# Key and value preparation split into a projection loop and an eight-batch pipeline, with the key split moved to GpSimd

**Profiler page.** One profiled execution on the slowest core, in us unless ns is written; L12 is line 12 of the kernel. 1 busy time (PEld: TensorE's weight loads), 2 busy tenths in 40 slices (PEclk: granted clock), 3 DMA queues, 4 the chain that ended last, 5 costly groups with the idle time before them and its releaser, 6 DMA issues. The chain is left out here.

```text
span 922.4 us, 16411 instructions
## 1 busy us (share of the span) xinstructions
PE 800.8 (87%) x5812; PEld 337.0 (37%) x5820; DVE 698.3 (76%) x1393; ACT 582.1 (63%) x1144; POOL 94.7 (10%) x239
## 2 busy tenths in 40 slices
PE   2876179983498999999999999999999999955997
PEld 1544158771012333333333333333333333244444
DVE  5545578857598999999999999999999993053443
ACT  1555745444104888888888888888888889942111
POOL 3000077712000000000000000000000000000000
PEclk9989579996556999999999999999999999975999
DMA  5322000000220000000000000000000000000000
GB/s 167 108 83 67 0 1 1 0 1 2 61 50 1 14 3 16 15 1 17 15 2 16 15 11 7 14 17 2 15 17 2 15 1 2 2 0 1 11 11 23
DMA packets 19907, 18.58 MB, mean 20 GB/s; under 512 B 6904, under 2 KB 16128, under 8 KB 19840
## 3 DMA queue, kind: packets, MB, share of 16 engines
q1 hardware_dynamic: 19840, 17.70, 6.7%
HBM read 14.46 MB, written 2.62 MB: 19 GB/s over the span
## 5 line engine op out<-in xcount | busy, mean ns | idle before, releaser
L1328 DVE TENSOR_REDUCE XS<-PS 128x1 f32<-128x512 f32 (+1 forms) x832 | 498.7, 663 | 36.1 <-PE PS L1423 34.3
L1273 ACT ACTIVATE Z<-PS 128x512 f32<-128x512 f32 x832 | 429.8, 602 | 73.8 <-PE PS L1461 71.2
L1423 PE MATMUL PS<-KSall,SCR 64*128 64x512 bf16 x768 | 268.9, 403 | 14.1 <-DMA SCR<-q_parts 13.5
L1461 PE MATMUL PS<-SCR,XS 64*128 64x512 bf16 x832 | 232.1, 378 | 2.8 <-DMA SCR<-XS 2.8
L1451 PE MATMUL PS<-SCR,KSall 64*128 64x512 bf16 x832 | 234.3, 381 | 0.0
L1470 PE MATMUL PS<-Z,Vall 128*32 128x512 f32 x1664 | 221.6, 605 | 0.6 <-ACT Z L1273 0.6
L1451 PEld LDWEIGHTS PS<-SCR,KSall 64*128 64x128 bf16 x832 | 59.2, 94 | 174.8 <-ACT Z L1273 149.0
L1423 PEld LDWEIGHTS PS<-KSall,SCR 64*128 64x128 bf16 x768 | 59.0, 94 | 104.7 <-DVE XS L1328 69.7
L1461 PEld LDWEIGHTS PS<-SCR,XS 64*128 64x128 bf16 x832 | 62.3, 95 | 50.0 <-DMA SCR<-XS 3.3
L1390 POOL TENSOR_TENSOR ONall<-XS 128x32 f32<-128x32 f32 x64 | 13.3, 241 | 369.1 <-PE PS L1461 327.9
L1470 PEld LDWEIGHTS PS<-Z,Vall 128*32 128x32 f32 x1664 | 32.8, 107 | 49.7 <-ACT Z L1273 39.7
(11 more groups left out here) (220 smaller groups left out, 817.4 us busy)
## 6 DMA issues: line engine op xcount, KB each, us to landing
SCR<-in_ctx SPq DMA_DIRECT2D x8, 768.0 KB
SCR<-q_parts SPq DMA_DIRECT2D x64, 48.0 KB
q_parts<-SCR SPq DMA_DIRECT2D x48, 32.0 KB
X<-in_x SPq DMA_DIRECT2D x2, 512.0 KB, 4.8
SCR<-q_parts SPq DMA_DIRECT2D x32, 32.0 KB
out<-X SPq DMA_DIRECT2D x4, 256.0 KB, 2.3
SCR<-q_parts SPq DMA_DIRECT2D x32, 16.0 KB
SCR<-XS SPq DMA_DIRECT2D x32, 6.0 KB
```

The source lines that it names most:

```text
L1273: nc.scalar.activation(PB[(p * KT + kt) % PBUFS][:, j, :], bank(fill_bank(n)), ACT.Exp).then_inc(fill_taken, 1)
L1328: nc.vector.tensor_reduce(out, of, axis=AX.X, op=ALU.max, negate=True).then_inc(unit_taken, 1)
L1423: last = nc.tensor.matmul(bank(slot), Q[:, qt * P:(qt + 1) * P], K[:, s * 512:(s + 1) * 512], start=True, stop=True)
L1461: nc.tensor.matmul(bank(fill_bank(n)), KSR[p // 2 % 2][rows, kt * P:(kt + 1) * P], QR[p % QBUFS][rows, j // 2 * 512:(j // 2 + 1) * 512], s ...
```

**Old kernel.**

| what | value |
|---|---|
| median of three runs | 924.23 us (923.67 to 925.68) |
| the profiled execution's own time | 924.34 us |
| its span | 922.4 us |
| TensorE matmuls busy | 800.8 us, 87% |
| VectorE busy | 698.3 us, 76% |
| ScalarE busy | 582.1 us, 63% |
| GpSimd busy | 94.7 us, 10% |

**Task.**

```python
# state-space mixer, on layernorm(x)
zxbcdt = x @ W_in                      # 128 -> 644 columns: z, xs, B, C, dt
dt = softplus(zxbcdt[..., -4:] + dt_bias)
decay = exp(-exp(A_log) * dt)
cos, sin = cos(dt * inv_freq), sin(dt * inv_freq)    # used in the recurrence over 256 tokens
...
# cross attention: 16 query heads share one key head and one value head of width 8
kp = ctx @ Wk + bk                     # (8, 1601, 128) -> (8, 1601, 8)
vp = ctx @ Wv + bv
```

**Patch.** The loop body is taken apart. All sixteen projections come first, straight from the normalised tokens, and the thirteen context transposes of batch 0 stand in four groups after the last four of the eight. Then eleven steps follow: in step s TensorE turns the key stack of batch s-3, the context of batch s, the key and value rows of batch s-1, and makes the keys and values of batch s. Half of the context copies go from VectorE to ScalarE. The split into three parts and the stacking of the keys go to GpSimd. The small chain stands in pieces between the steps, and its angle tiles have memory of their own. The transposed context, the transposed tokens and the keys have two buffers each. All bodies are unrolled, with plain counts for the waits.

```diff
         XC = scr([NT, D])
-        SQ = scr([NT, D])
+        CTXT = [scr([2048]) for _ in range(2)]
         CTX = [scr([KT, D]) for _ in range(2)]
-        CTXT = scr([2048])
-        xns = scr([CH, D])
-        xnT = scr([CH, P])
+        xnT = [scr([CH, P]) for _ in range(2)]
         KVT = scr([512])
-        KF = scr([16, DK])
+        KF = [scr([16, DK]) for _ in range(2)]
         KR = scr([16, DK])
         KPt = [scr([16, DK], bf16) for _ in range(PARTS)]
         KST = scr([16, P], bf16)
-        first_top = taken[0]
-        ANG = CTX[0][:, 0:8, :].rearrange("p a b -> p (a b)").rearrange("p (n h i) -> p n h i", n=NT, h=NH)
-        TR = CTX[1][:, 0:8, :].rearrange("p a b -> p (a b)").rearrange("p (n h i) -> p n h i", n=NT, h=NH)
-        T2 = CTXT[:, 0:1024].rearrange("p (n h i) -> p n h i", n=NT, h=NH)
+        ANG, TR, T2 = [scr([NT * NH, PAIRS]).rearrange("p (n h) i -> p n h i", n=NT) for _ in range(3)]
...
-            XN, ZX, STACK, CTXB, KV = 0, (1, 2), 4, (5, 6), 7
-            BC = [bank(3)[:, 0:2 * NS + NH], bank(XN)[:, CH * P:CH * P + 2 * NS + NH]]
+            XN, ZX, BCB, CTXB, KV, STACK = 0, (1, 2), (3, 7), (4, 5, 6, 4), (1, 2), (0, 3)
+            CTX_TILES = (4, 4, 4, 1)
+            BC = [bank(k)[:, 0:2 * NS + NH] for k in BCB]
+            CUMB = bank(BCB[1])[:, 0:P]
+            def after(eng, sem, n):
+                if n > 0:
+                    eng.wait_ge(sem, n)
...
+                def load_context(b):
+                    main = ctx_1024[b, 0:(KT - 1) * P, :].rearrange("(p j) d -> p j d", p=P)
+                    if b > 1:
+                        for q in range(4):
+                            sp.wait_ge(ctx_turned[q], b - 1)
+                    sp.dma_start(CTX[b % 2][:, 0:KT - 1, :], main).then_inc(ctx_in[b % 2], 16)
+                    sp.dma_start(CTX[b % 2][0:TAIL, KT - 1, :], ctx_1024[b, (KT - 1) * P:S, :]).then_inc(ctx_in[b % 2], 16)
...
+                def split_keys(b):
+                    s = Steps(pool, split_made, b, K_STEPS)
+                    pool.wait_ge(v_saved, b + 1)
+                    s(nc.gpsimd.tensor_copy(KPt[0], KF[b % 2]))
+                    s(nc.gpsimd.tensor_tensor(KR, KF[b % 2], KPt[0], ALU.subtract))
+                    s(nc.gpsimd.tensor_copy(KPt[1], KR))
+                    s(nc.gpsimd.tensor_tensor(KPt[2], KR, KPt[1], ALU.subtract))
+                    s.end()
+                def stack_keys(b):
+                    after(pool, ks_turned[1], b)
                     at = 0
                     for j in range(PARTS):
                         n = PER_PART[j]
                         to = KST.rearrange("p t (half r) -> p t half r", half=2)[:, :, :, at:at + n * DK]
                         to = to.rearrange("p t half (i d) -> p t half i d", d=DK)
-                        last = nc.scalar.copy(to, KPt[j].unsqueeze(2).unsqueeze(2).to_broadcast([P, 16, 2, n, DK]))
+                        last = nc.gpsimd.tensor_copy(to, KPt[j].unsqueeze(2).unsqueeze(2).to_broadcast([P, 16, 2, n, DK]))
                         at += n * DK
                     last.then_inc(k_stacked, 1)
+                    pool.wait_ge(k_stacked, b + 1)
+                for b in range(B):
+                    split_keys(b)
+                    stack_keys(b)
...
+                keep_xnT(0)
+                for b in range(B):
                     keep_projected(b, 0)
+                    if b + 1 < B:
+                        keep_xnT(b + 1)
                     keep_projected(b, 1)
...
+                    if b in (B - 3, B - 1):
+                        keep_ctxT(0, b - (B - 4))
+                for s in range(B + 3):
+                    if s >= 3:
+                        keep_stack(s - 3)
+                    if 0 < s < B:
+                        keep_ctxT(s, 1)
+                        keep_ctxT(s, 3)
+                    if s < B:
+                        keep_kv(s)
+                    if s == 0:
+                        soft_exponentials()
+                    if s == 1:
+                        soft_logarithm()
+                    if s == 3:
+                        carry_decays()
+                    if s == 6:
+                        angles()
+                    if s == 7:
+                        gate_z()
...
+                for b in range(B):
                     keep_bcd(b, 0)
                     keep_bcd(b, 1)
...
-                    m(nc.vector.tensor_scalar(Wout[:, k, :], Wout[:, k, :], nw[:, k:k + 1], None, ALU.mult))
+                    if b in (B - 4, B - 2):
+                        keep_ctxT(0, b - (B - 4))
+                soft_argument()
+                for s in range(B + 3):
+                    if 0 < s < B:
+                        keep_ctxT(s, 0)
+                        keep_ctxT(s, 2)
+                    if s >= 3:
+                        keep_stack(s - 3)
+                    if 1 <= s <= B:
+                        read_keys(s - 1)
+                    if s == 1:
+                        soft_correction()
+                    if s == 2:
+                        steps_of_time()
+                    if s == 3:
+                        keep_sums()
+                    if s == 4:
+                        reduce_angles()
+                    if s == 5:
+                        bound_angles()
+                    if s == 6:
+                        scale_wout()
...
+                def turn_xn(b):
+                    pe.wait_ge(tokens_normed, b // 2 + 1)
+                    after(pe, xnT_saved, b)
+                    for c in range(CH):
+                        last = nc.tensor.transpose(bank(XN)[:, c * P:(c + 1) * P], XC[:, 2 * b + c, :], ident)
+                    last.then_inc(xn_turned, 1)
+                def project(b, c):
+                    pe.wait_ge(xnT_saved, b + 1)
+                    after(pe, z_saved[c], b)
+                    after(pe, bcd_saved[c], b)
+                    nc.tensor.matmul(bank(ZX[c]), xnT[b % 2][:, c, :], Win[:, 0:2 * DI], start=True, stop=True)
+                    nc.tensor.matmul(BC[c], xnT[b % 2][:, c, :], Win[:, 2 * DI:], start=True, stop=True).then_inc(projected[c], 1)
+                def turn_ctx(b, q):
+                    if q == 0:
+                        pe.wait_ge(ctx_in[b % 2], 32 * (b // 2 + 1))
+                    after(pe, ctxT_saved[q], b)
+                    if q == 0:
+                        after(pe, ctxT_saved[3], b)
+                    if q == 3:
+                        pe.wait_ge(ctxT_saved[0], b + 1)
+                    for t in range(CTX_TILES[q]):
+                        last = nc.tensor.transpose(bank(CTXB[q])[:, t * P:(t + 1) * P], CTX[b % 2][:, 4 * q + t, :], ident)
                     last.then_inc(ctx_turned[q], 1)
...
+                def make_kv(b):
+                    if b == 0:
                         pe.wait_ge(kv_set, 16 * N_KEYS)
+                    if b < 2:
+                        pe.wait_ge(z_saved[b], B)
...
+                def turn_stack(b):
+                    pe.wait_ge(k_stacked, b + 1)
+                    if b == 0:
+                        pe.wait_ge(xnT_saved, B)
+                        pe.wait_ge(bcd_saved[0], B)
+                        pe.wait_ge(bcd_saved[1], B)
+                    for part, tiles in enumerate((range(8), range(8, KT))):
+                        after(pe, ks_saved[part], b)
+                        for t in tiles:
+                            last = nc.tensor.transpose(bankb(STACK[part])[:, (t % 8) * P:(t % 8 + 1) * P], KST[:, t, :], identb[:, :])
+                        last.then_inc(ks_turned[part], 1)
...
                 turn_xn(0)
+                for b in range(B):
+                    project(b, 0)
+                    if b + 1 < B:
+                        turn_xn(b + 1)
+                    project(b, 1)
+                    if b >= B - 4:
+                        turn_ctx(0, b - (B - 4))
+                for s in range(B + 3):
+                    if s >= 3:
+                        turn_stack(s - 3)
+                    if 0 < s < B:
+                        for q in range(4):
+                            turn_ctx(s, q)
+                    if 1 <= s <= B:
+                        turn_kv(s - 1)
+                    if s < B:
+                        make_kv(s)
+                    if s == 2:
+                        sum_decays()
```

More of the change, by code:

```diff
@@ L113 @@
 QUARTERS = 4
-MID_E, MID_U, MID_DT, MID_CUM, K_STEPS = 2, 3, 11, 15, 3
+MID_E, MID_U, MID_DT, MID_CUM, K_STEPS = 2, 3, 11, 15, 4
 def moments(eng, sems, k, X, BS, MV, st, arrived=None):
@@ L425, in _ @@
                           (RT[:, :], router)]
-                for n, (to, what) in enumerate(small):
+                keys = [(WkvS[:, 0:DK], Wk), (WkvS[:, DK:2 * DK], Wv)]
+                keys += [(bkvS[32 * j:32 * j + DK, :], col(bk)) for j in range(4)]
+                keys += [(bkvS[32 * j + DK:32 * j + 2 * DK, :], col(bv)) for j in range(4)]
+                load_context(0)
+                for to, what in keys:
```

(192 more changed lines are left out.)

180 lines of the change are left out of this document (46 added, 134 removed).

**Predicted.** GpSimd was taken as the first block's new limit: projections and first context to 43 us, first keys to 50, eight batches to 98, end near 100.5, 14.5 us sooner, so 909.7 us; predicted 910 us, range 901 to 920 us.

**After the run.** New time over old: 0.9726, so faster.

The changed kernel takes 897.87 us (median, 896.0 to 900.88) against 923.95 us for the kernel before (median of its runs up to this comparison): 26.1 us less. The ratio is 0.9726, with a 95% interval of 0.9686 to 0.9767.

The account below looks back on a forecast made before the run.

Parts of the forecast that it names:

- Direction and place: First block: ends 14.5 us before 114.99 us, what follows unchanged; chance of faster by over 0.2% is 0.85.
- the choice of the limit: GpSimd, handed splitting and stacking, expected to be the new limit: 5.3 to 7 us a batch, likely 6.
- the terms ahead of the keys: First block: start near 13.5 us, projections and first context to 43 us, steps until first keys are read to 50 us.
- The prediction's path: First block: projections to 43 us, first keys to 50 us, eight GpSimd batches to 98 us, end near 100.5 us.
- The projections with the first context: First block: eight batches of projections at about 3.4 us each and the first context take 29 us, to 43 us.
- The way from there to the first keys: After the projections: two steps until the first keys are read, with table loads, about 7 us, to 50 us.
- The eight batches: GpSimd's split and stacking for eight batches, likely 6 us each, take 48 us, to 98 us.
- what follows them: End of the first block: after GpSimd's batches at 98 us, the last turn and copy end near 100.5 us.
- The start: First projection starts after a quarter of the 4.17 us normalisation, near 13.5 us.
- the 17.7 us behind the pipeline: First block: small chain between VectorE and ScalarE stands some 17.7 us behind the key pipeline; the change runs it between steps.
- the 18.5 us: Key stack: TensorE idled 18.5 us behind ScalarE's stacking copies; splitting and stacking are handed to GpSimd.

Follow-up runs that it names:

- the exchange: Kernel before, with VectorE splitting the keys ahead of keeping the older stack in each body; 908.66 us, ratio 0.9855.

**Why the time fell by more than predicted.**

**The main cause is that TensorE, in its own fixed order, hardly waits any more for a key stack that is still being made.** Before, a body's split of the keys stood in VectorE's order behind the copy of the older stack, that copy behind TensorE's turn of it, and the new stack's copies behind the split; TensorE stood 18.5 us behind ScalarE's copies over the block. The change turns a stack two steps after its keys were read. Six of the eight turns then wait for nobody, and the last two wait 7.7 us together. Turning the stack one step sooner, with GpSimd's work and the rest of the changed kernel as they are, took 923.63 us, the time of the kernel before, with 26.1 us of waiting for the stack. From the other side, the kernel before with only the split put ahead of that copy took 908.66 us, 15 us less, with 9.4 us of waiting left.

**Direction and place: right.** The prediction said faster, by the first block alone, with nothing behind it changed. The block ends 25.1 us sooner and the rest took 808.5 us against 809.4 us.

**The step that failed in its mechanism is the choice of the limit.** The prediction made GpSimd the new limit, at 5.3 to 7 us a batch, likely 6, so 48 us for eight. Undisturbed, GpSimd split one batch in 42.93 - 41.16 = 1.8 us and stacked it in 2.15 us, 3.9 us together, less than the 4.14 us of a step that holds little of the small chain; eight batches at that pace are 31 us. The stacking copies were scaled by their columns from a 256-column float copy of 543 ns, a mean into which copies of 400 to 867 ns went. In the changed kernel 512 and 768 bfloat16 columns took 614 and 824 ns: 256 columns more cost 210 ns, so by these two lengths some 190 ns of each copy don't grow with its columns, and the 400 ns of the shortest float copies lie on the same line. The three copies took 754 ns in the mean, where ScalarE had taken 758 ns. The Trainium skill, "GPSIMD Engine Reference", section 4.1, Engine selection, says that GpSimd runs one-input operations at roughly line rate; these copies agree, as far as ScalarE's 758 ns can serve as the measure. From the first split to the end of the last stacking (41.16 to 85.14 + 2.15 = 87.29 us) eight batches took 46.1 us. That this comes near 48 us is luck, as two errors cancel: the pace was put too slow, and the pieces of the small chain between the steps were put at nothing. With the chain behind the steps, the same stretch took 72.97 + 2.15 - 42.70 = 32.4 us, so the pieces make up some 13.7 us of the 46.1 us.

**The number: the terms ahead of the keys were sized too high.** The prediction's path ended at 100.5 us, and the changed block ends at 89.87 us, 10.6 us sooner; that is most of the 12.1 us between the forecast 910 us and 897.87 us, and brings the time below the range. The projections with the first context, the largest miss, were to be done by 43 us, at 3.4 us a batch; they were done at 36.99 us, at 2.39 us a batch, which is 6.0 us. The sum had added the durations of matmuls and something for handoffs; in the trace the records overlap, as a wide matmul of 1.02 us starts at 19.33 us and the narrow one behind it at 20.19 us. The way from there to the first keys was put at 7 us and took 41.16 - 36.99 = 4.2 us, which is 2.8 us. The eight batches give 1.9 us, and what follows them took as long as forecast. The start was nearly right: the first token transposes stand at 13.11 us and the first projection's matmul at 14.23 us, where 13.5 us was forecast; before, the first token transposes stood at 17.36 us.

**What the prediction expected of the small chain: mostly wrong.** It named the 17.7 us behind the pipeline first among the losses, and its sum let the block end with the last turn and copy, with no price for the chain's pieces in the steps. In place the pieces cost 10.8 us in steps 1 to 7 and 3.6 us in the last steps; alone the chain takes 15.7 us. Put behind the steps again, with the rest of the change kept, the kernel took 899.98 us, which the times can't tell from 897.87 us.

**What the prediction said of the stack: the wait was named, its cause was not.** It laid the 18.5 us at ScalarE's copies and spoke of the hand-over to GpSimd, not of the order. With the copies alone on GpSimd the kernel before took 921.5 us, and TensorE waited 19.2 us for GpSimd. With split and stacking back on VectorE and ScalarE in the new order, the place in ScalarE's queue decided: 922.88 us with the copies behind the key-and-value copy and the chain's pieces, 906.47 us with them ahead. So GpSimd is not the cause by itself. Within the new order the move to GpSimd is worth the last 8.6 us by the medians; that this comes from a queue in which nothing else of the pipeline stands ahead of the stack is argued, not shown by a run of its own.

**How far this is shown.** By the traces, the 25.1 us are 4.2 us of earlier start (13.11 and not 17.36 us), 6.1 us less matmul time (56.47 and not 62.6 us), at a granted clock of 0.92 and not 0.84 in the mean, and 14.7 us less idle time of TensorE from its first transposes to the block's end. Its waits for the stack fell by 11.9 us, from 19.6 to 7.7 us, though 4.2 us of the former stood beside the small chain. The gains of the single runs don't add up, since each hides behind the others: 15 us for the exchange, at most 3.0 us for the chain. The earlier start was not run alone, nor was half of the context copies going to ScalarE, nor the second buffers of the transposed context, the tokens and the keys.

**What to carry to other kernels.**

When an engine with a fixed order waits for a product, follow the chain back to the instruction that could have started first, and look at what stands ahead of it in its own engine's order: here, moving the split ahead of one other copy was worth 15 us and turning the stack one step later 25.8 us, while moving the copies alone to a free engine gave nothing that could be measured. Work filled between the steps of a pipeline is free only where the engine has slack at that point; price a piece by what stands behind it in the queue, not by the idle share: the chain's pieces cost 14.4 us between the steps and 15.7 us behind them. Size a copy from undisturbed rows of more than one length, as a part of it need not grow with the columns, and a loop's pace from rows in which it runs unbroken.

**What the runs showed that was not expected.**

GpSimd's short operations stretch up to four times while VectorE reduces the angles. GpSimd rows of the changed kernel: a cast and a subtraction beside VectorE's 1024-column operations, then both kinds undisturbed.

```profile
64.02 1.16 POOL L461 CAST SCR<-SCR 128x128 bf16<-128x128 f32 x1
...
65.26 1.31 POOL L462 TENSOR_TENSOR SCR<-SCR 128x128 f32<-128x128 f32 x1
...
70.94 0.29 POOL L461 CAST SCR<-SCR 128x128 bf16<-128x128 f32 x1
...
71.31 0.43 POOL L462 TENSOR_TENSOR SCR<-SCR 128x128 f32<-128x128 f32 x1
```

VectorE's rows of that time, which ended at 65.03 and 66.28 us, close to the ends of the cast at 65.18 us and of the subtraction at 66.57 us:

```profile
63.59 1.44 DVE L657 SCALAR_TENSOR_TENSOR SCR<-SCR 128x1024 f32<-128x1024 f32 x1
65.06 1.22 DVE L658 SCALAR_TENSOR_TENSOR SCR<-SCR 128x1024 f32<-128x1024 f32 x1
```

A cast took 1.16 us and not 0.29 us, a subtraction 1.31 us and not 0.43 us. The Trainium skill, "SBUF — State Buffer", section Who interferes with whom, says that a VectorE instruction with two inputs in SBUF contends with a GpSimd instruction that reads SBUF, and that the later one is held until the first ends; these ends agree to within 0.3 us. It cost TensorE no wait here: the turn that needed this stack, at 70.98 us, stood behind none, as the stack had two steps of time.

The second surprise is TensorE's clock. The profile shows two levels, a granted share of 1.00 (2.4 GHz) and of 0.50 (1.2 GHz); the 0.81 to 0.82 of the kernel before between 53 and 71 us is a mean over stretches at either. With the split put ahead of the older stack's copy the share stayed at 1.00 there, and eight records of the wide projection matmul took 4.2 us and not 6.1 us in those 18 us. Over the whole block the 388 matmuls took 57.12 us and not 62.6 us, so some 5.5 us of the 15 us that this exchange gained are matmul time and not the shorter wait. The busy share does not tell the two apart: TensorE was busy 85% of the 18 us before, (7.27 + 8.07) / 18, and 84% with the exchange. In the kernel before, the share fell to 0.50 near 53, 63 and 73 us, each time within about 1 us of the end of a wait of 2.1 to 2.2 us for the stack; waits as long, which ended at 42.98 and 84.04 us, were followed by no fall. With the exchange the waits were 0.6 to 0.7 us, and no fall came before 78 us. So long waits and falls stand together here, but that the wait brings the fall is not shown.
